# Layer norms of a graph network: a reordered first stage with a per-partition bias, held weights and a fused dot product

### What is the reference?

```python
logits = el[src] + er[dst] + rel_w[etype]      # el = x @ head_w + head_b, er = x @ tail_w + tail_b
...
x = layernorm(x + attention(x, ...))            # layer 0: softmax over the edges of a target
x = layernorm(x + x @ W_self + h_neigh @ W_neigh + b)
x = layernorm(x + message(x, edge_attr, W, edge_w, b))
x = layernorm(x + sort_conv(x, ...))            # two sorted convolutions with batch norms
```

### What was edited?

The statistics of z of tile n-2, not n-1, now share the table with those of tile n, and z has two PSUM tiles. The product is turned round: the weights are held and the transposed x1 streams past them, 512 columns at a time, so that the product comes out transposed (psq). ScalarE copies it out with the bias as a per-partition column, and TensorE transposes it back into psz. The multiply and the reduction of the gathered rows become four operations that multiply and sum in one pass, into a small tile that is then copied. The two index tables of the edges lie interleaved in one table, so that one copy takes the place of two. The edge phase of the second layer (edge_layer_phase, layer 1) reads its indices from that table, and one small load of the bias column joins the constants.

```diff
@@ -295,8 +295,9 @@
                 nc.vector.reciprocal(rdeg[:], fwd[:]).then_inc(pe_ready, 1)
                 for j, (n, _tile) in enumerate(outs):
                     dve.wait_ge(transposed, j + 1)
-                    nc.vector.tensor_copy(t[n][:, :].rearrange("p (q c) -> p c q", c=C4),
-                                          ps[j][:, :, 0:Q]).then_inc(used, 1)
+                    to = (t[n][:, :].rearrange("p (q c) -> p c q", c=C4) if n in t else
+                          t["ends"][:, :, "gd".index(n[0]), :].rearrange("p q c -> p c q"))
+                    nc.vector.tensor_copy(to, ps[j][:, :, 0:Q]).then_inc(used, 1)
                 dve.wait_ge(used, len(outs))
 
             @block.tensor
...
@@ -380,7 +382,7 @@
     assert NG == NCH and (N - (NG - 1) * GROUP) % T == 0
     with env.phase() as ctx:
         g = [env.sb(ctx, f"ends{b}", [P, C4, 2, D]) for b in range(4)]
-        idx = [env.sb(ctx, f"idx{b}", [P, 2, C4], I32) for b in range(4)]
+        idx = [env.sb(ctx, f"idx{b}", [P, 2 * C4], I32) for b in range(4)]
         prod = env.sb(ctx, "prod", [P, C4, 2 * D])
         hw = env.sb(ctx, "head_tail_w", [P, 2 * D])
         xin = [env.sb(ctx, f"xin{b}", [P, T, D]) for b in range(4)]
@@ -388,7 +390,10 @@
         o2 = [env.sb(ctx, f"x2_{b}", [P, T, D]) for b in range(2)]
         xt = env.sb(ctx, "x1_t", [P, T, P])
         psx = env.ps(ctx, "psx", [P, T, P])
-        psz = env.ps(ctx, "psz", [P, T, D])
+        zt = env.sb(ctx, "z_t", [P, T, P])
+        lt = [env.sb(ctx, f"logits{b}", [P, C4]) for b in range(2)]
+        psq = env.ps(ctx, "psq", [P, T, P])
+        psz = [env.ps(ctx, f"psz{b}", [P, T, D]) for b in range(2)]
         norm = RowNorm(env, ctx, 2 * T)
         S = env.sem
         sp_waited = S("sp_has_waited")
@@ -403,6 +408,7 @@
             S("variance_ready"), S("std_ready"), S("factors_ready"), S("variance_link"), S("factor_link"))
         ids_written, normed1, normed2, x1_transposed, x1_copied, z_ready = (
             S("ids_written"), S("x1_ready"), S("x2_ready"), S("x1_transposed"), S("x1_t_copied"), S("z_ready"))
+        product, product_copied, logit_link = S("x1_times_w_t"), S("x1_times_w_t_copied"), S("logit_link")
 
         def here(i, b):
             return not isinstance(i, int) or 0 <= 4 * i + b < NCH
@@ -420,7 +426,7 @@
                         for s in range(2):
                             pool.indirect_dma_start(
                                 out=g[b][:, k, s, :], out_offset=None, in_=x[:, :],
-                                in_offset=bass.IndirectOffsetOnAxis(ap=idx[b][:, s, k:k + 1], axis=0)
+                                in_offset=bass.IndirectOffsetOnAxis(ap=idx[b][:, s * C4 + k:s * C4 + k + 1], axis=0)
                                 ).then_inc(gathered[b], 16)
                 quads(pool, NCH, body)
 
@@ -448,11 +454,11 @@
                                      flat(o1[b1 % 2][:])).then_inc(x1_stored[b1 % 2], 16)
                         hold(sp, sp_waited, gathered[b1], 128 * (i1 + 1))
                         sp.dma_start(xe[bass.ds(falling(NCH, n, P), P), :], xe_tile(b1)).then_inc(ends_stored[b1], 16)
-                    i2, b2 = back(i, b, 2)
-                    if here(i2, b2):
-                        hold(sp, sp_waited, normed2, n - 1)
-                        sp.dma_start(x2[bass.ds((n - 2) * GROUP, GROUP), :].rearrange("(p t) d -> p (t d)", t=T),
-                                     flat(o2[b2 % 2][:])).then_inc(x2_stored[b2 % 2], 16)
+                    i3, b3 = back(i, b, 3)
+                    if here(i3, b3):
+                        hold(sp, sp_waited, normed2, n - 2)
+                        sp.dma_start(x2[bass.ds((n - 3) * GROUP, GROUP), :].rearrange("(p t) d -> p (t d)", t=T),
+                                     flat(o2[b3 % 2][:])).then_inc(x2_stored[b3 % 2], 16)
 
                 def xe_tile(b):
                     return g[b][:].rearrange("p k s d -> p (k s d)")
@@ -461,7 +467,7 @@
                 sp.wait_ge(cleared, 1)
                 load_x(0, 0)
                 load_x(0, 1)
-                quads(sp, NCH, body, 2)
+                quads(sp, NCH, body, 3)
                 for b in range(4):
                     sp.wait_ge(ends_stored[b], 16 * ((NCH - b + 3) // 4))
                 for b in range(2):
@@ -473,6 +479,15 @@
             def _(act):
                 def body(i, b):
                     n, j = 4 * i + b, b % 2
+                    i1, b1 = back(i, b, 1)
+                    i2, b2 = back(i, b, 2)
+                    if here(i1, b1):
+                        act.wait_ge(product, n)
+                        wait_past(act, z_ready, n - 1)
+                        for h in range(2):
+                            part = slice(h * C4, (h + 1) * C4)
+                            ins = nc.scalar.activation(zt[:, part, :], psq[:, part, :], ACT.Identity, bias=t["b1"][:, 0:1], scale=1.0)
+                        ins.then_inc(product_copied, 1)
                     act.wait_ge(var_ready, n + 1)
                     norm.root(j).then_inc(std_ready, 1)
                     act.wait_ge(factors_ready, n + 1)
@@ -481,39 +496,42 @@
                         for k in range(T):
                             ins = norm.apply(o1[j][:, k, 0:D], xin[b][:, k, :], j, k)
                         ins.then_inc(normed1, 1)
-                    i1, b1 = back(i, b, 1)
-                    if here(i1, b1):
-                        wait_past(act, x2_stored[1 - j], 16 * (2 * i1 + b1 // 2))
+                    if here(i2, b2):
+                        wait_past(act, x2_stored[j], 16 * (2 * i2 + b2 // 2))
                         for k in range(T):
-                            ins = norm.apply(o2[1 - j][:, k, :], psz[:, k, :], j, T + k)
+                            ins = norm.apply(o2[j][:, k, :], psz[j][:, k, :], j, T + k)
                         ins.then_inc(normed2, 1)
                     if here(i, b):
-                        wait_past(act, z_ready, n)
+                        wait_past(act, product, n)
                         act.wait_ge(x1_transposed, n + 1)
                         for h in range(2):
                             ins = nc.scalar.copy(xt[:, h * C4:(h + 1) * C4, :], psx[:, h * C4:(h + 1) * C4, :])
                         ins.then_inc(x1_copied, 1)
-                quads(act, NCH, body, 1)
+                quads(act, NCH, body, 2)
 
             @block.tensor
             def _(pe):
                 def body(i, b):
                     n, j = 4 * i + b, b % 2
-                    pe.wait_ge(normed1, n + 1)
-                    wait_past(pe, x1_copied, n)
-                    for k in range(T):
-                        ins = nc.tensor.transpose(psx[:, k, :], o1[j][:, k, 0:D], t["ident"][:])
-                    ins.then_inc(x1_transposed, 1)
-                    wait_past(pe, normed2, n)
-                    pe.wait_ge(x1_copied, n + 1)
-                    for k in range(T):
-                        if k % C4 == 0:
-                            nc.tensor.matmul(flat(psz[:, k:k + C4, :]), t["ones"][0:1, :], flat(t["b1row"][0:1, :, :]),
-                                             start=True, stop=False)
-                        ins = nc.tensor.matmul(psz[:, k, :], xt[:, k, :], t["wp"][:], start=False,
-                                               stop=(k % C4 == C4 - 1))
-                    ins.then_inc(z_ready, 1)
-                quads(pe, NCH, body)
+                    if here(*back(i, b, 1)):
+                        pe.wait_ge(product_copied, n)
+                        wait_past(pe, normed2, n - 2)
+                        for k in range(T):
+                            ins = nc.tensor.transpose(psz[1 - j][:, k, :], zt[:, k, :], t["ident"][:])
+                        ins.then_inc(z_ready, 1)
+                    if here(i, b):
+                        pe.wait_ge(normed1, n + 1)
+                        wait_past(pe, x1_copied, n)
+                        for k in range(T):
+                            ins = nc.tensor.transpose(psx[:, k, :], o1[j][:, k, 0:D], t["ident"][:])
+                        ins.then_inc(x1_transposed, 1)
+                        wait_past(pe, product_copied, n)
+                        pe.wait_ge(x1_copied, n + 1)
+                        for h in range(2):
+                            part = slice(h * C4, (h + 1) * C4)
+                            ins = nc.tensor.matmul(flat(psq[:, part, :]), t["wp"][:], flat(xt[:, part, :]), start=True, stop=True)
+                        ins.then_inc(product, 1)
+                quads(pe, NCH, body, 1)
 
             @block.vector
             def _(dve):
@@ -526,33 +544,33 @@
 
                 def indices(i, b):
                     n = 4 * i + b
-                    nc.vector.tensor_copy(idx[b][:, 0, :], t["gidx"][:, bass.ds(falling(NCH - 1, n, C4), C4)])
-                    nc.vector.tensor_copy(idx[b][:, 1, :], t["didx"][:, bass.ds(falling(NCH - 1, n, C4), C4)]
-                                          ).then_inc(idx_ready, 1)
```

(41 more changed lines are left out.)

### Where does the old version spend its time?

The page is one execution under the profiler, slowest core; times in us unless marked ns, Lnnn a source line. Parts: engine busy times, 40 slices in busy tenths (PEclk is TensorE's granted clock), DMA queues, the critical chain, the costliest instruction groups (busy, mean ns, idle before and its releaser), DMA issues. The chain is left out here.

```text
span 7182.1 us, 93408 instructions
## 1 busy us (share of the span) xinstructions
PE 5206.0 (72%) x20340; PEld 3097.7 (43%) x20340; DVE 4153.1 (58%) x13088; ACT 2706.0 (38%) x7115; POOL 3404.7 (47%) x3242
## 2 busy tenths in 40 slices
PE   2444444444547886887878768887999989999886
PEld 1322322322325664665555544444555532222665
DVE  3333333333336666776555569998999964444333
ACT  1333333333334554565555543332222223333332
POOL 3333333333315776665544445554555532322677
PEclk9999999999999997888888889999999975555898
DMA  2333333333327997999999987676766743333654
GB/s 88 130 132 119 131 130 121 131 129 121 132 85 247 298 289 248 342 341 299 333 330 333 327 270 208 208 206 189 222 220 223 223 135 134 129 128 126 207 195 145
DMA packets 1009407, 1437.21 MB, mean 200 GB/s; under 512 B 261236, under 2 KB 563755, under 8 KB 1009320
## 3 DMA queue, kind: packets, MB, share of 16 engines
q1 hardware_dynamic: 902696, 1214.43, 52.4%
q0 software_dynamic: 106624, 221.81, 9.5%
HBM read 802.13 MB, written 644.89 MB: 201 GB/s over the span
## 5 line engine op out<-in xcount | busy, mean ns | idle before, releaser
L421 POOL DMA_INDIRECT ends<-in_x,idx x784 | 741.3, 946 | 1304.7 <-DVE idx L530 1071.9
L727 POOL DMA_INDIRECT rows<-x,gi x784 | 799.7, 1020 | 654.7 <-DVE gi L1006 377.9
L116 DVE BATCH_NORM_STATS2 stats<-psz 128x6 f32<-128x128 f32 x784 | 164.9, 283 | 1313.8 <-PE psz L513 1313.8
L139 ACT ACTIVATE out<-psy,nbias,rstd 128x128 f32<-128x128 f32 x2352 | 871.0, 460 | 89.0 <-DVE nbias L1037 64.2
L1213 PE MATMUL psh<-order,cwd 128*128 128x512 f32 x1568 | 725.3, 605 | 188.1 <-DVE order L1301 188.1
L130 ACT ACTIVATE std<-var 128x16 f32<-128x16 f32 (+2 forms) x445 | 94.0, 211 | 1995.2 <-DVE var L127 1991.0
L505 PE MATMUL psx<-ident,x 128*128 128x128 f32 x784 | 193.0, 428 | 898.3 <-ACT x L139 898.3
L116 DVE BATCH_NORM_STATS2 stats<-psy 128x6 f32<-128x128 f32 x2352 | 509.9, 283 | 422.7 <-PE psy L1448 378.0
L1143 POOL DMA_INDIRECT rows<-x_and_h,gi x392 | 424.6, 1083 | 411.7 <-DVE gi L1264 306.6
L1143 POOL DMA_INDIRECT rows<-x,gi x392 | 432.0, 1102 | 357.3 <-DVE gi L1264 259.8
L1213 PEld LDWEIGHTS psh<-order,cwd 128*128 128x128 f32 x1568 | 281.7, 189 | 632.4 <-DVE order L1301 351.1
(11 more groups left out here) (268 smaller groups left out, 10965.5 us busy)
## 6 DMA issues: line engine op xcount, KB each, us to landing
nodes<-x SPq DMA_DIRECT2D x196, 512.0 KB
x_and_h<-nodes_out SPq DMA_DIRECT2D x98, 1024.0 KB, 8.1
same<-next_same SPq DMA_DIRECT2D x294, 256.0 KB
x3t<-x3t SPq DMA_DIRECT2D x294, 256.0 KB
x<-x SPq DMA_DIRECT2D x98, 528.0 KB, 2.8
same<-next_same SPq DMA_DIRECT2D x196, 257.0 KB
x_ends<-ends SPq DMA_DIRECT2D x98, 512.0 KB, 3.6
x<-x SPq DMA_DIRECT2D x98, 512.0 KB, 4.3
```

The source lines that it names most:

```text
L116: ins = self.nc.vector.bn_stats(self.st[:, at + k, :], source(k))
L139: return self.nc.scalar.activation(to, source, ACT.Identity, bias=self.nbias[j][:, col:col + 1], scale=self.rstd[j][:, col:col + 1])
L421: pool.indirect_dma_start(out=g[b][:, k, s, :], out_offset=None, in_=x[:, :], in_offset=bass.IndirectOffsetOnAxis(ap=idx[b][:, s, k:k + 1] ...
L727: pool.indirect_dma_start(out=src[b][:, k, :], out_offset=None, in_=io["table"][:, :], in_offset=bass.IndirectOffsetOnAxis(ap=gi[b][:, k:k ...
```

### What were the times without the change?

| what | before |
| --- | --- |
| time, median of 3 | 7193.02 us (7189.79 to 7197.0) |
| profiled execution | 7183.84 us, span 7182.1 us |
| TensorE matmul busy | 5206.0 us (72%) |
| VectorE busy | 4153.1 us (58%) |
| GpSimd busy | 3404.7 us (47%) |
| ScalarE busy | 2706.0 us (38%) |
| root of the variances, mean of all forms (line 130) | 211 ns |
| gathers of the first stage, first and last start | 88.0 and 2048.6 us |

### What happened to the run time?

The kernel now needs 10.8% less time.

The changed kernel takes 6414.94 us (median of 4, 6410.57 to 6423.78) against 7195.01 us before: ratio 0.8917, 95% interval 0.8902 to 0.8933, so 780 us less. The profiled execution took 6414.11 us, span 6412.3 us.

What follows compares the result with a forecast made beforehand. The prediction took a serial ring of waits in the first stage's 98 steps as the bound: 3.1 + 2.7 + 1.2 + 4.1 + 1.1 + 0.5 + 0.6 = 13.3 us, saving 740 us, hence 6,455 us (range 6,370 to 6,560).

Steps and rivals of the forecast that it cites:

- The ring and its sum: First stage: one chain of waits through VectorE, ScalarE and TensorE sets the step, falling from 20.8 to 13.3 us.
- The price of the product: TensorE, first stage: two products of 512 columns cost what two bias pairs cost, 4.1 us instead of 8.1.
- predicted saving of 740 us: First stage: 98 steps, each 7.5 us shorter; the rest of the program keeps its work.
- variance, logit product and reduction: Step before the change: after the product's statistics and before the factors, 4.4 us more to 1024.47 by the timeline.
- What was said to be off the ring: First stage: VectorE does product statistics, variance, multiply and reduction while ScalarE and TensorE work; about 7 us VectorE work a step.
- The 8 extra transposes: TensorE, first stage: 2.0 us a step that fit beside root, factors and first norm.
- DMA share: First stage: rises from 0.37 to about 0.58, not full.
- The other side: First stage: gathers, store and VectorE become a serial 21 us ring, time 7,210 us; chance of slower 0.02.
- a gain of 4 us in the ring: First stage, TensorE: bias matmuls go and the turned product takes 4.1 us instead of 8.1 in the ring.
- the old ring: First stage before: factors, two norms, copies, bias and product, statistics, variance, logit product and reduction in one 20.8 us chain.
- The clock: TensorE, denser, might change clock either way; 2.4 GHz in the product would take off up to another 150 us.

### Why was the prediction right?

**The main cause.** The statistics of the product two steps later, with two PSUM tiles for it, took the kernel out of a ring in which each step waited for its own product: before, the next first norm could start only after the product, its statistics, variance, logit product and factors. VectorE waited 1,313.8 us for the product in the stage before and 2.8 us in the changed kernel. With the later statistics and the two tiles alone the kernel took 6184.97 us, 1,009 us less than before and more than the 780 us of the whole change. The turned product alone brought 126 us, the fused logit product alone 79 us. In the whole change the fused product brings nothing (two passes in its place: 6408.77 us against 6414.94 us), and the turned product takes back 230 us of what the later statistics give (the single copy of the indices, also in that difference, was not tried alone).

**The ring and its sum: right in mechanism, two terms a little too long.** The prediction had a step fall from 20.8 to 13.3 us, by the sum of first norm, second norm, copies, product, copy with bias, root and factors. The changed kernel's step is 12.7 us on average. In the step from 808.75 to 821.07 us of its timeline, 12.3 us and one of the quicker ones, the terms are 3.1 (predicted 3.1), 2.7 (2.7), 1.2 (1.2), 3.4 (4.1), 1.15 (1.1), and 0.75 for root, factors and hand-overs (1.1). In a usual step the product takes 3.9 us, with its hand-over, and the step 12.7 to 12.9 us. The price of the product was taken from the bias matmuls of before, 1,129 ns each; the four turned ones have a mean of 1,086 ns. The predicted saving of 740 us became 780, the predicted 6,455 us 6,415. One reading of the step before was wrong without entering the sum: variance, logit product and reduction were put at 4.4 us up to 1024.47 us, but from the end of the statistics at 1021.04 us they are 3.4 us.

**What was said to be off the ring was off it.** VectorE waits 6.1 us a step for the root (245.2 us in 40 waits), so by the trace its statistics, its variance and its logit product cost nothing; for the logit product the kernel with two passes shows it. The 8 extra transposes run beside factors and first norm: from product to product the steps from 828.11 and 840.92 us took 12.8 and 12.7 us, with transposes back of 1.10 us in the one and 1.97 us in the other. DMA share rose from 0.37 to 0.60, foretold as 0.58, and VectorE waited for transfers less than 10 us in the whole stage.

**The other side.** The feared ring of gathers, store and VectorE did not form: GpSimd waits about 3 us a step for the store of its buffer to land, and then makes its 8 gathers in 10 us inside a 12.7 us step. Its wait reads as an effect of the step's length: with the later statistics alone, where the step shrinks to 10.3 us, that wait is gone.

**The step of the argument that was wrong though the time was right.** The prediction counted the turned product as a gain of 4 us in the ring, 8.1 us of bias and product against 4.1. That compares it with the old ring. Once the statistics come later, as the kernel with that part alone shows, ScalarE's next root and norms don't need the product: only TensorE itself and the next copy of a transposed tile do, and the long product runs beside root and norms, in a ring of 10.3 us a step that is no longer than the gathers. The changed kernel puts the copy with bias at the head of ScalarE's step, so ScalarE waits 157.0 us of 500 for the product before it may start the next first norm. Moving that one copy behind the first norm, operations unchanged, took the ratio from 0.8917 to 0.8678, some 172 us; so most of the 230 us is the place of the wait, not the work. The remaining 56 us or so are a step of 10.9 instead of 10.3 us. In that kernel the step is set by a ring through the transposes back and VectorE's statistics of them (VectorE waits 424.3 us for them in the stage); no run took this ring apart.

**The clock.** The prediction allowed for up to 150 us off, should the product run at 2.4 GHz; half of its own 4.1 us would be 98 x 2.05 = 200 us. In the changed kernel the granted clock of 500 us of the stage is 0.56 on average, where 0.50 is the level of 1.2 GHz and 1.00 that of 2.4 GHz. The 8 transposes back of one step took 1.97 us, those of the next 1.09 us. The two windows hold start and end, length, busy time and instructions of TensorE's matmuls and weight loads, of VectorE, ScalarE and GpSimd, then granted clock, DMA share and GB/s:

```profile
808.20:810.10 1.90, 1.90 (x8) 1.53 (x8) 1.81 (x10) 1.35 (x4) 1.45 (x2) 0.50 0.19 54
820.50:821.70 1.20, 1.09 (x8) 0.86 (x8) 1.10 (x7) 0.67 (x3) 0.90 (x2) 1.00 0.22 55
```
```profile
808.16 1.97 PE L520 MATMUL psz<-ident,z_t 128*128 128x128 f32 x8 [1.51 <-ACT z_t L489]
```

So the stage stayed mostly at the lower level, with short spells at the upper one. Where a spell fell on the product, as at 815.79 us (3.34 us instead of 3.75), the step was the shorter one; where it fell on the transposes back alone it gained nothing. With the later statistics alone such a spell went with the step of 10.3 us, and its absence with the one of 11.1 us.

### What carries over to other kernels?

When no engine is busy for half of a step, write the ring of waits down and ask which result could be used one step later; one more buffer and a lag were worth 1,009 us here, and changing operations inside the old ring 126 and 79. Then write down the ring that remains after that part alone before adding the next: an operation that saves engine time but makes the in-order engine of the ring wait at the head of its step can cost more than it saves, and moving it behind work that doesn't need it can win it back. The Trainium skill (Perfetto Trace Analysis, Identifying Performance Opportunities) says to optimize the engine with the highest occupancy first, with other measures than busy time for TensorE and DMA, and then to find what blocks that engine's gaps and make those dependencies start sooner or complete faster. In the first stage of the kernel before no engine was busy for half of the time and the DMA share was 0.37, so the first rule alone names no limit; changing the product of the busiest one, TensorE, brought 126 us. The trace agrees with the second: what blocked TensorE's gaps was a norm that waited, through VectorE, for TensorE's own product, and breaking that gave the 1,009 us.

### What did the runs show of the hardware?

The granted clock of the kernel before is recorded as 1.00 for the whole first stage, yet its 8 transposes of 128x128 took 1.97 us, as long as in the changed kernel where the record says 0.50, and almost twice the 1.09 us where it says 1.00 there:

```profile
1007.40:1009.50 2.10, 1.97 (x8) 1.57 (x8) 0.00 (x0) 2.10 (x8) 1.56 (x2) 1.00 0.47 149
```
```profile
1007.46 1.97 PE L505 MATMUL psx<-ident,x 128*128 128x128 f32 x8 [8.98 <-ACT x L139]
```

A record of 1.00 over a stretch is therefore to be checked against the length of a known matmul. The Trainium skill (TensorE: Matmul & The Clock Gate, Seeing it yourself) says that the trace events of the clock have been seen to be unreliable on trn2; these durations agree with it. Which level the whole stage before was at is read from the durations and was not tested by a run of its own.

With the later statistics alone the mean length of a bias matmul fell from 1,129 to 960 ns:

```profile
L511 PE MATMUL psz<-b1row,ones 1*128 1x512 f32 x392 | 402.9, 1129 | 180.1 <-ACT x_t L494 180.1
```
```profile
L511 PE MATMUL psz<-b1row,ones 1*128 1x512 f32 x392 | 339.4, 960 | 159.2 <-ACT x_t L494 159.2
```

The busy time of TensorE alone doesn't order the clocks of these kernels. In 500 us of the stage the granted clock was 0.61 with 419.58 us busy (later statistics alone), 0.56 with 284.17 us (changed kernel) and 0.71 with 287.71 us (changed kernel with the copy with bias moved). What made it higher in the last is open.

A fused multiply and sum over 256 elements is recorded as two instructions, 0.42 us and 0.08 us, that follow each other every 0.35 us; four of them take 1.4 us, against 2.45 us of busy time for one multiply and one reduction over 1,024 elements.
